# Graph-network kernel: in the plain neighbour sums the one-hot tile becomes the stationary operand and the gathered rows the moving one

## The chip, the cores and the metric

The kernel runs on one core of one Trainium2 chip, as one launch. The metric is the device time of that launch in microseconds (us), lower is better. The kernel before takes 14052.17 us (median of three runs, 14051.13 to 14052.46).

## The reference

Four graph layers run one after the other on 12500 nodes of 128 features and 200000 edges (`src`, `dst`, sorted by `dst`), all in float32. Each takes `h = relu(layernorm(x))` and adds its result to `x`.

```python
# layer 0: three SAGE steps
count = segment_sum(ones, dst);  inv = 1 / (count + 1)
for W, b in ((W0, b0), (W1, b1), (W2, b2)):
    agg = segment_sum(x[src], dst)
    x = relu(concatenate([x, agg * inv], -1) @ W + b)
# layer 1: graph attention over the same edges, then a feed-forward block
# layer 2: aggr = segment_sum(relu(h[src] + edge_attr), dst), then two matmuls with batch norms
# layer 3: x + segment_sum(x[src] + edge_attr, dst)
```

So the sum over neighbours `segment_sum(table[src], dst)` stands in the program five times beside the attention: three times in layer 0 (the first also counts), once with edge messages in layer 2, once in layer 3. The change concerns the four that gather plain rows, without edge messages.

## The kernel before

**Layout.** Features lie on the 128 partitions and nodes along the columns. `regionA`, `regionB` and `regionC` hold one such 128 x 12500 array each. The rows to be gathered lie in device memory as node-major tables (`rows_a`, `rows_b`).

**A pass.** `aggregate(net, tag, table, extra, follow)` makes one pass over all edges. They are cut into tiles of 128 edges; 8 tiles (GT) make a group, 16 tiles (HALF, two groups) a half, two halves an iteration, and there are 49 iterations (NIT), so 98 halves and 1568 tiles. In each half:

- GpSimd (POOL) issues 16 indirect DMAs, L761, one for each tile. Each brings 128 table rows to `work`, with an edge on each partition. There are two row buffers, one for each half; before it fills one again it waits for `summed` (L758), that is until TensorE is done with the half of the iteration before. It also waits for the indices of the iteration (`index_ready`, L753).
- VectorE (DVE) compares each edge's target, relative to its group's first node, with the numbers 0 to 79 (W = 80). This one instruction, L871, makes the half's one-hot tiles, 128 edges x 80 nodes each.
- TensorE (PE) multiplies, L823: for each tile the gathered rows (128 edges x 128 features) are stationary and the one-hot tile moves, so that the sum of a group stands in PSUM as 128 features x 80 nodes, in a bank of its own.
- VectorE adds this to 80 columns of `regionA` at the group's first node, L905, which it loads into a register (L896). In the counting pass the tile counts are summed too (L879, L828, L902).

```python
# aggregate, VectorE, one iteration i (before)
stage_index(net, following, following % 2).then_inc(index_ready, 1)
for h in range(S):
    add(i, h)
    if follow and h == S - 1:
        due_chunks(net, dve, i, i + 1, lambda c: follow.vector(dve, c), ...)
    compare(dve.snap(i + 1), h)
    messages(dve.snap(i + 1), h)      # does nothing in a plain pass
```

**What follows inside a pass.** The dense work behind a pass is done in 25 chunks of 500 nodes, and a chunk is worked off as soon as all its edges are in. `due_chunks` (L668) looks up in a table, after each iteration, which chunks have come due. TensorE, VectorE, ScalarE and SyncE work on a chunk together: `Sage` after the first and second pass (a matrix product, ReLU, turning the result into table rows), `Project` after the third (a matrix product, two layer norms, the attention's projection), `Finish` after the last (sums, turning, the store of the output). In `Project` VectorE's first instruction on a chunk is L1115, TensorE's first L1150 and its last L1164.

**Order.** Every engine runs its own instruction stream in the order written, and engines wait for each other on semaphores. VectorE and TensorE come to a due chunk behind the iteration's sums, and what stands behind the chunk in their streams waits for it. The passes and the stages between them follow one another; each stage ends with a barrier.

The changed places are the calls in `program`:

Of the kernel before, what the change touches and what calls it, by code (L numbers as in the profile page):

```python
# [19 lines left out]
ALU = mybir.AluOpType  # L20
# [3 lines left out]
N = 12500  # L24
E = 200000
D = 128
# [27 lines left out]
class Net:  # L54
# [22 lines left out]
    def sem(self, name):  # L77
        x = self.stage_ctx.enter_context(self.nc.semaphore(name))
        self.stage_sems.append(x)
        return x  # L80
# [70 lines left out]
def each_pair(eng, body):  # L151

    with eng.Fori(0, NIT // 2) as j:  # L153
        for k in range(2):
            body(eng.snap(j * 2 + k), k)
    body(NIT - 1, 0)
# [522 lines left out]
def aggregate(net, tag, table=None, extra=None, follow=None):  # L679
# [47 lines left out]
    with nc.Block() as block:  # L727
# [117 lines left out]
        def _(dve):  # L845
# [20 lines left out]
            with dve.Fori(0, R) as r:  # L866
# [42 lines left out]
                def all_added(count):  # L909

                    dve.wait_ge(added, count + 2 * GPH)
                    dve.sem_inc(moved, 1)
# [24 lines left out]
            if follow:  # L937
                due_chunks(net, dve, NIT - 1, None, lambda c: follow.vector(dve, c),
                           lambda: all_added(R * (NIT * 2 * GPH)))


class Sage:
# [1103 lines left out]
def program(nc, dram, out):  # L2046
    with ExitStack() as ctx:
        net = Net(nc, ctx, dram)
        allocate(net)
        for step in (  # L2050
                lambda: prepare(net),

                lambda: normalise(net, "n0", first=True, table=net.TA),
                lambda: aggregate(net, "agg0", net.TA, "count",
                                  Sage(net, "sage0", "L0_gnn_W0", "L0_gnn_b0", net.TB, first=True)),
                lambda: aggregate(net, "agg1", net.TB, None,
                                  Sage(net, "sage1", "L0_gnn_W1", "L0_gnn_b1", net.TA)),
                lambda: aggregate(net, "agg2", net.TA, None, Project(net, "project")),

                lambda: gat_pass(net),  # L2060
                lambda: gat_merge(net),
                lambda: gat_output(net),

                lambda: normalise(net, "n2", keep=True, table=net.TB),
                lambda: aggregate(net, "agg4", net.TB, "edges"),
                lambda: gin_output(net),

                lambda: normalise(net, "n3", table=net.TA),
                lambda: aggregate(net, "agg5", net.TA, None, Finish(net, "finish", out))):
            with net.stage():  # L2070
                step()

# [26 lines left out]
```

## Time and profile before

| what | value |
|---|---|
| runs: median (lowest to highest) | 14052.17 us (14051.13 to 14052.46) |
| the profiled execution: time, span | 14088.08 us, 14086.3 us |
| mean granted TensorE clock, share of full speed | 0.557 |
| busy: POOL, PE, DVE, ACT | 9587.0, 6508.1, 3370.9, 1062.0 us |
| plain passes: first gather to last gather's end | 308 to 2373, 2407 to 4450, 4479 to 6696, 12027 to 14064 us |

Times within the trace are us from the start of the span. "Busy" counts an engine's own work, not waits, branches, register loads or the issue of DMAs; an indirect DMA on POOL does count, since GpSimd builds its descriptors. A chain "x16" is 16 instructions that the view has merged into one row. A float32 matmul shows as two PE records.

### The profile page before, as it was taken

The page shows a single profiled execution, that of the slowest core. Times are in us where ns is not written, and L with a number is a line of the kernel's source. Part 1 is how long each engine was busy: PE and PEld are TensorE (multiplying, and loading weights), DVE is VectorE, ACT ScalarE, POOL GpSimd, SP SyncE. Part 2 cuts the span into 40 slices and gives each one's busy share as a digit, 9 for nine tenths or more (in the row PEclk, how much of TensorE's full clock was granted, in tenths as well). Part 3 has the DMA queues.
Part 4 walks back from the last instruction along what each step waited for, and adds up shares of the span by engine and source line. Part 5 has one row for each costly group of instructions (what it writes and reads, how often), then busy time and mean ns, then how long its engine had stood idle before and what let it go on. Part 6 is the DMA issues. An engine that isn't in the chain of part 4 may idle for free. (4 is left out here: it accounts for less than half of the span.)

```text
span 14086.3 us, 109679 instructions
## 1 busy us (share of the span) xinstructions
PE 6508.1 (46%) x30570; PEld 5501.5 (39%) x30571; DVE 3370.9 (24%) x6077; ACT 1062.0 (8%) x2079; POOL 9587.0 (68%) x9490
## 2 busy tenths in 40 slices
PE   3444443334333444444355554666666666333333
PEld 2333333333333232322244444336666663333333
DVE  4222222111111222222333333352122214111111
ACT  1000000000000000000111111140000002000000
POOL 1777776777776666667577777317777771677777
PEclk9555555555555555555566666585555557555555
DMA  3221221222222222222222222123333332222222
GB/s 95 53 53 52 53 53 49 53 53 54 53 54 50 59 61 61 61 60 63 47 55 54 54 55 55 59 83 99 93 95 95 95 95 81 69 59 60 60 60 57
DMA packets 502638, 904.96 MB, mean 64 GB/s; under 512 B 171985, under 2 KB 324470, under 8 KB 500896
## 3 DMA queue, kind: packets, MB, share of 16 engines
q0 software_dynamic: 301056, 623.59, 17.2%
q1 hardware_dynamic: 201412, 279.27, 6.0%
q8 instruction: 87, 1.43, 0.0%
q14 instruction: 83, 0.68, 0.0%
HBM read 795.34 MB, written 106.87 MB: 64 GB/s over the span
## 5 line engine op out<-in xcount | busy, mean ns | idle before, releaser
L761 POOL DMA_INDIRECT work<-rows_a,index x4704 | 4651.2, 989 | 1755.3 <-issue 1545.0
L823 PE MATMUL psum<-onehot,work 128*128 128x80 f32 x12544 | 2636.4, 405 | 4269.8 <-DMA work<-rows_a,index 3058.2
L823 PEld LDWEIGHTS psum<-onehot,work 128*128 128x128 f32 x12544 | 2551.9, 314 | 4373.9 <-issue 4373.9
L761 POOL DMA_INDIRECT work<-rows_b,index x3136 | 3200.8, 1021 | 1110.0 <-issue 1088.6
L1276 POOL DMA_INDIRECT regionC<-attention_rows,index x1568 | 1688.7, 1077 | 568.0 <-issue 477.6
L905 DVE TENSOR_TENSOR regionA<-regionA,psum 128x80 f32 x980 | 230.6, 235 | 4739.4 <-PE psum L823 4737.9
L823 PE MATMUL psum<-onehot,regionB 128*128 128x80 f32 x3136 | 717.1, 423 | 888.6 <-ACT regionB L742 888.6
L823 PEld LDWEIGHTS psum<-onehot,regionB 128*128 128x128 f32 x3136 | 688.1, 332 | 908.9 <-issue 908.9
L871 DVE TENSOR_TENSOR onehot<-rel_n,window 128x1280 f32<-128x1280 f32 x490 | 730.1, 1491 | 179.8 <-issue 175.2
L181 POOL COPY work<-regionB 128x500 f32 (+1 forms) x75 | 45.5, 606 | 1042.6 <-DVE regionB L644 1042.6
L834 PE MATMUL psum<-onehot,regionB 128*128 128x80 f32 x3136 | 709.7, 421 | 0.0
L834 PEld LDWEIGHTS psum<-onehot,regionB 128*128 128x128 f32 x3136 | 692.5, 333 | 0.0
L890 DVE TENSOR_TENSOR regionB<-work,regionB 128x2048 f32<-128x2048 f32 x98 | 224.8, 2293 | 1680.3 <-DMA work<-rows_b,index 1675.5
L1391 PE MATMUL psum<-ident,turn 128*128 128x128 f32 x49 | 23.0, 470 | 1053.2 <-ACT turn L1332 1053.2
L902 DVE TENSOR_TENSOR regionC<-regionC,psum 128x80 f32 x392 | 92.8, 237 | 1471.2 <-PE psum L828 1423.9
L1391 PEld LDWEIGHTS psum<-ident,turn 128*128 128x128 f32 x49 | 8.9, 181 | 1068.3 <-issue 1068.3
L742 ACT ACTIVATE regionB<-regionB 128x2048 f32<-128x2048 f32 x98 | 187.2, 1910 | 2052.2 <-DVE regionB L890 2052.2
L1004 ACT ACTIVATE turn<-psum,small 128x500 f32<-128x500 f32 x50 | 33.9, 677 | 4045.5 <-PE psum L990 4045.5
L879 DVE TENSOR_REDUCE regionC<-onehot 128x160 f32<-128x1280 f32 x98 | 225.2, 2298 | 3.4
L1609 DVE TENSOR_TENSOR regionC<-regionC 128x2048 f32<-128x2048 f32 x98 | 220.2, 2288 | 0.0
L1529 DVE TENSOR_TENSOR turn<-psum,small 128x128 f32<-128x128 f32 x49 | 14.3, 292 | 850.2 <-PE psum L1396 850.2
L1420 PE MATMUL psum<-turn,work 128*128 128x16 f32 x1568 | 212.7, 283 | 0.3 <-ACT work L1336 0.3
(327 smaller groups left out, 6818.7 us busy)
## 6 DMA issues: line engine op xcount, KB each, us to landing
regionB<-in_edge_attr SPq DMA_DIRECT2D x195, 512.0 KB, 4.2
work<-rows_a,index POOLq DMA_INDIRECT x4704, 2.5
work<-rows_b,index POOLq DMA_INDIRECT x3136, 2.5
regionC<-attention_rows,index POOLq DMA_INDIRECT x1568
x_transposed<-regionA SPq DMA_DIRECT2D x75, 250.0 KB, 6.5
rows_a<-regionC SPq DMA_DIRECT2D x50, 250.0 KB
h_transposed<-regionB SPq DMA_DIRECT2D x50, 250.0 KB, 2.4
regionB<-h_transposed SPq DMA_DIRECT2D x2, 6250.0 KB, 25.4
```

Source lines behind the costliest of these rows:

```text
L742: nc.scalar.activation(msgs[h], msgs[h], ACT.Relu).then_inc(relued[h], 1)
L761: pool.indirect_dma_start(rows3[h][:, t, :], None, table, bass.IndirectOffsetOnAxis(ap=net.index[:, k, h * ST + t:h * ST + t + 1], axis=0) ...
L823: last = nc.tensor.matmul(bank_of(h, q, 0), msgs3[h][:, t, 0:D], onehot[:, h * ST + t, :], start=(k == 0), stop=(k == GT - 1))
L834: last = nc.tensor.matmul(bank_of(h, q, 1), lhs, onehot[:, h * ST + t, :], start=(k == 0), stop=(k == GT - 1))
L871: nc.vector.tensor_tensor(onehot[:, h * ST:(h + 1) * ST, :], net.rel_n[:, bass.ds(i * 2 * HALF + h * ST, ST)].unsqueeze(2) .broadcast_to([ ...
L879: nc.vector.tensor_reduce(piles[h].rearrange("p (q w) -> p q w", w=W), onehot[:, h * ST:(h + 1) * ST, :].rearrange("p (q k) w -> p q w k", ...
L890: nc.vector.tensor_tensor(msgs[h], rows[h], attr[h], ALU.add).then_inc(message[h], 1)
L902: nc.vector.tensor_tensor(Cc[0:high[1], bass.ds(at, W)], Cc[0:high[1], bass.ds(at, W)], bank_of(h, q, 1), ALU.add)
L905: nc.vector.tensor_tensor(A[:, bass.ds(at, W)], A[:, bass.ds(at, W)], bank_of(h, q, 0), ALU.add).then_inc(added, 1)
L1276: pool.indirect_dma_start(ring[s][:, t, :], None, net.XH, bass.IndirectOffsetOnAxis(ap=net.index[:, k, t:t + 1], axis=0)).then_inc(gathere ...
L1420: m = T.matmul(bank(4)[:, q * 16:(q + 1) * 16], flipped[:, q * P:(q + 1) * P], blocks[:, q // 2 * 16:q // 2 * 16 + 16], start=True, stop=True)
L1609: V.tensor_tensor(by_head, by_head, x[:, :, D:D + H].unsqueeze(3) .broadcast_to([P, HALF, H, C]), ALU.mult).then_inc(message[h], 1)
```

## The change

The four plain passes now call a new function, `plain_pass`. The pass with edge messages and the attention stay as they are.

- TensorE: for each tile the one-hot tile (128 edges x 80 nodes) is stationary and the gathered rows (128 edges x 128 features) move. A group's sum now stands in PSUM as 80 nodes x 128 features, so it has to be turned.
- VectorE copies the two sums of a half from PSUM to SBUF in one instruction (80 x 256, `hold`, L1074).
- TensorE turns them back with two transposes (`lift`, L1014), behind the sums of the next half.
- VectorE adds them to `regionA` (`add`, L1081) one half later than before.
- VectorE's order is now: copy, compare for the next iteration, add of the half before, and so on; the due chunks come at the end of an iteration, one iteration later than before. POOL waits for `packed`, which TensorE raises when the sums of a half are done.

```diff
+def plain_pass(net, tag, table, follow, count=False):
...
+                        pool.wait_ge(packed[h], n + 1)
...
+                def sums_of(n, h):
+                    pe.wait_ge(piled[h], n + 1)
+                    pe.wait_ge(gathered[h], n * 16 * HALF + 16 * HALF)
+                    pe.wait_ge(held[h], n + 1)
+                    for q in range(GPH):
+                        for t in range(q * GT, (q + 1) * GT):
+                            m = T.matmul(bank(h)[0:W, q * D:(q + 1) * D], onehot[h][:, t, :], rows[h][:, t, :],
+                                         start=(t == q * GT), stop=(t == q * GT + GT - 1))
+                        if count:
+                            m = T.matmul(bank(h)[:, 256 + q * W:256 + (q + 1) * W], net.ones[:, :],
+                                         piles[h][:, q * W:(q + 1) * W], start=True, stop=True)
+                    m.then_inc(packed[h], 1)
+
+                def lift(n, h):
+                    pe.wait_ge(held[h], n + 2)
+                    pe.wait_ge(added, n * G + h * GPH + GPH)
+                    for q in range(GPH):
+                        t = T.transpose(bank(2 + h)[:, q * W:(q + 1) * W], staged[h][:, q * D:(q + 1) * D],
+                                        net.ident[0:W, 0:W])
+                    t.then_inc(turned[h], 1)
...
+                with pe.Fori(0, NIT - 1) as j:
+                    n = pe.snap(r * NIT + j)
+                    following = pe.snap(r * NIT + j + 1)
+                    sums_of(following, 0)
+                    lift(n, 1)
+                    sums_of(following, 1)
+                    lift(following, 0)
+                    due_chunks(net, pe, j, j + 1, lambda c: follow.tensor(pe, c))
+                lift(pe.snap(r * NIT + (NIT - 1)), 1)
...
+                def hold(i, n, h):
+                    at = bases(i, h) if count else None
+                    dve.wait_ge(packed[h], n + 2)
+                    dve.wait_ge(turned[h], n + 1)
+                    for q in range(GPH if count else 0):
+                        dve.wait_ge(counted, n * G + h * GPH + q + 1)
+                        V.tensor_tensor(Cc[:, bass.ds(at[q], W)], Cc[:, bass.ds(at[q], W)],
+                                        bank(h)[:, 256 + q * W:256 + (q + 1) * W], ALU.add).then_inc(counted, 1)
+                    V.tensor_copy(staged[h], bank(h)[0:W, 0:2 * D]).then_inc(held[h], 1)
+
+                def add(i, n, h):
+                    at = bases(i, h)
+                    dve.wait_ge(turned[h], n + 2)
+                    for q in range(GPH):
+                        dve.wait_ge(added, n * G + G + h * GPH + q)
+                        V.tensor_tensor(A[:, bass.ds(at[q], W)], A[:, bass.ds(at[q], W)],
+                                        bank(2 + h)[:, q * W:(q + 1) * W], ALU.add).then_inc(added, 1)
...
+                def turn(i, n, before=None, more=True):
+                    if more:
+                        following = 1 if before is None else dve.snap(i + 1)
+                        stage_index(net, following, 1 if before is None else following % 2).then_inc(index_ready, 1)
+                    hold(i, n, 0)
+                    if more:
+                        compare(following, dve.snap(n + 1), 0)
+                    if before:
+                        add(*before, 1)
+                    hold(i, n, 1)
+                    if more:
+                        compare(following, dve.snap(n + 1), 1)
+                    add(i, n, 0)
...
+                with dve.Fori(0, NIT - 2) as j:
+                    n = dve.snap(r * NIT + j)
+                    turn(dve.snap(j + 1), dve.snap(n + 1), (j, n))
+                    due_chunks(net, dve, j, j + 1, lambda c: follow.vector(dve, c),
+                               lambda: all_added((r * NIT + j) * G + G))
...
-                lambda: aggregate(net, "agg2", net.TA, None, Project(net, "project")),
+                lambda: plain_pass(net, "agg2", net.TA, Project(net, "project")),
```

The other three calls change in the same way; the first passes `count=True`.

The first place is VectorE's stream in the third pass, from the last sum of an iteration to the first instruction on a due chunk. `due` is the table of due chunks, L1115 is the chunk's first instruction. Before:

```order
L905 TENSOR_TENSOR regionA<-regionA,psum 128x80
L670 ISA
L670 TENSOR_LOAD due
L670 ISA x2
L671 ISA
L671 TENSOR_LOAD due
L671 ISA x2
L911 REGISTER_ALU
L674 COMPARE_AND_BRANCH
L675 UNCONDITIONAL_BRANCH
L675 ISA
L1115 TENSOR_TENSOR regionA<-regionA,regionC 128x500
```

Now the same engine's stream at the same place, from the copy of an iteration's last half (the chunk's first instruction, now L1301, follows behind the same loads of `due`):

```order
L1074 COPY regionC<-psum 80x256
L1050 ISA
L1050 TENSOR_TENSOR onehot<-rel_n,window 128x1280
L1061 ISA
L1061 TENSOR_LOAD base_now
L1080 ISA
L1081 ISA
L1081 TENSOR_TENSOR regionA<-regionA,psum 128x80
L1080 REGISTER_ALU
L1081 ISA
L1081 TENSOR_TENSOR regionA<-regionA,psum 128x80
L670 REGISTER_ALU
```

A copy, a compare and two additions now stand between the end of TensorE's sums and the due check; before, it was one addition (the other ran while TensorE summed), and the compare stood behind the chunk.

The second place is TensorE's stream in the same pass, an iteration up to its due check. Before, the four groups of an iteration, each behind a wait for the additions:

```order
L815 ISA
L820 ISA
L823 MATMUL psum<-onehot,work 128x80 x8
L820 REGISTER_ALU
L823 MATMUL psum<-onehot,work 128x80 x8
L820 REGISTER_ALU
L823 MATMUL psum<-onehot,work 128x80 x8
L820 REGISTER_ALU
L823 MATMUL psum<-onehot,work 128x80 x8
L839 COMPARE_AND_BRANCH
L670 ISA
```

Now (the first operand named is the moving one):

```order
L999 ISA
L1003 MATMUL psum<-work,onehot 80x128 x16
L1012 ISA
L1014 MATMUL psum<-ident,regionC 128x80 x2
L1003 MATMUL psum<-work,onehot 80x128 x16
L1011 REGISTER_ALU
L1012 ISA
L1014 MATMUL psum<-ident,regionC 128x80 x2
L670 ISA
L670 TENSOR_LOAD due
```

The 32 matmuls of an iteration remain, with their operands exchanged, and two transposes stand behind each half. POOL's stream keeps its 32 indirect DMAs for an iteration and its two kinds of waits.

## Rows read from the trace of the kernel before

**Rows 1.** The page's head: span and instructions.
```profile
span 14086.3 us, 109679 instructions
```

**Rows 2.** The costliest group: busy us, mean ns; idle time before, releaser.
```profile
L761 POOL DMA_INDIRECT work<-rows_a,index x4704 | 4651.2, 989 | 1755.3 <-issue 1545.0
```

**Rows 3.** The plain passes: length; busy PE, PEld, DVE, ACT, POOL; PEclk; DMA.
```profile
308.00:2373.00 2065.00, 875.12 (x3684) 789.89 (x3684) 562.66 (x684) 43.97 (x72) 1563.40 (x1568) 0.51 0.20 53
2407.00:4450.00 2043.00, 797.86 (x3296) 713.12 (x3296) 221.31 (x367) 43.97 (x72) 1536.54 (x1568) 0.51 0.20 53
4479.00:6696.00 2217.00, 923.01 (x3684) 644.41 (x3684) 462.04 (x545) 135.86 (x240) 1552.74 (x1568) 0.56 0.22 60
12027.00:14064.00 2037.00, 718.76 (x3200) 691.41 (x3200) 251.81 (x415) 14.06 (x24) 1535.05 (x1568) 0.50 0.22 60
```

**Rows 4.** All instructions of L761: ns minimum, median, maximum.
```profile
L761 POOL DMA_INDIRECT work<-rows_a,index x4704: 939/945/2258, 308.3 to 14062.6; - x196
```

**Rows 5.** Timeline of a half in the last pass: start, length, engine, line.
```profile
13003.47 7.11 PE L823 MATMUL psum<-onehot,work 128*128 128x80 f32 x32 [13.71 <-DMA work<-rows_a,index]
...
13010.81 0.24 DVE L905 TENSOR_TENSOR regionA<-regionA,psum 128x80 f32 x1 [3.15 <-PE psum L823]
13010.82 0.94 POOL L761 DMA_INDIRECT work<-rows_a,index  x1 [0.31 <-PE psum L823]
13011.03 1.49 DVE L871 TENSOR_TENSOR onehot<-rel_n,window 128x1280 f32<-128x1280 f32 x1
13012.06 1.28 POOL L761 DMA_INDIRECT work<-rows_a,index  x1 [0.30 <-issue]
```

**Rows 6.** POOL's waits in the third pass: total us, times, longest.
```profile
POOL work L761 <- PE psum L823: 185.3, 65, 9.0
```

**Rows 7.** POOL's waits in the second pass.
```profile
POOL work L761 <- PE psum L823: 21.3, 70, 0.3
```

**Rows 8.** Timeline of the third pass around a due chunk.
```profile
5200.10 7.11 PE L823 MATMUL psum<-onehot,work 128*128 128x80 f32 x32 [13.28 <-DMA work<-rows_a,index]
...
5207.43 0.24 DVE L905 TENSOR_TENSOR regionA<-regionA,psum 128x80 f32 x1 [3.17 <-PE psum L823]
5209.35 0.68 DVE L1115 TENSOR_TENSOR regionA<-regionA,regionC  x1 [1.68 <-issue]
...
5237.87 2.18 PE L1161 MATMUL psum<-weights,turn 128*125 128x136 f32 x8 [5.97 <-ACT turn L1187]
...
5241.64 1.84 PE L1164 MATMUL psum<-turn,weights 128*8 128x500 f32 x2
5243.41 7.40 PE L823 MATMUL psum<-onehot,work 128*128 128x80 f32 x64
...
5247.69 1.49 DVE L871 TENSOR_TENSOR onehot<-rel_n,window 128x1280 f32<-128x1280 f32 x1
5248.05 1.95 POOL L761 DMA_INDIRECT work<-rows_a,index  x1 [8.96 <-PE psum L823]
```

**Rows 9.** Stretches of that chunk, columns as in rows 3.
```profile
5237.80:5240.00 2.20, 2.13 (x9) 2.13 (x10) 0.56 (x2) 0.01 (x1) 1.29 (x1) 0.50 0.20 52
...
5245.00:5247.00 2.00, 2.00 (x21) 2.00 (x19) 0.24 (x1) 0.26 (x1) 0.00 (x0) 1.00 0.12 31
```

**Rows 10.** VectorE's copies, whole span: busy us, mean ns.
```profile
L1929 DVE COPY regionA<-psum 128x500 f32 x24 | 16.3, 679 | 56.2 <-PE psum L1980 56.2
L626 DVE COPY work<-regionC 125x512 f32 x18 | 7.5, 419 | 0.0
...
L1106 DVE COPY weights<-psum 128x128 f32<-128x128 f32 x1 | 0.3, 283 | 0.0
```

**Rows 11.** Timeline of the end of the first pass.
```profile
2380.86 3.62 PE L823 MATMUL psum<-onehot,work 128*128 128x80 f32 x16
...
2385.28 0.23 DVE L905 TENSOR_TENSOR regionA<-regionA,psum 128x80 f32 x1
...
2387.17 3.28 DVE L977 RECIPROCAL regionC<-regionC  x1 [1.30 <-issue]
```

More of the change, by code:

```diff
@@ L2053, in program @@
                 lambda: normalise(net, "n0", first=True, table=net.TA),
[L2054 to L2057, printed above, removed]
-                lambda: aggregate(net, "agg2", net.TA, None, Project(net, "project")),
+                lambda: plain_pass(net, "agg0", net.TA,
+                                   Sage(net, "sage0", "L0_gnn_W0", "L0_gnn_b0", net.TB, first=True), count=True),
+                lambda: plain_pass(net, "agg1", net.TB,
+                                   Sage(net, "sage1", "L0_gnn_W1", "L0_gnn_b1", net.TA)),
+                lambda: plain_pass(net, "agg2", net.TA, Project(net, "project")),
                 lambda: gat_pass(net),
@@ L2068, in program @@
                 lambda: normalise(net, "n3", table=net.TA),
-                lambda: aggregate(net, "agg5", net.TA, None, Finish(net, "finish", out))):
+                lambda: plain_pass(net, "agg5", net.TA, Finish(net, "finish", out))):
             with net.stage():
```

105 lines of the change are left out of this document (added).

## Prediction

> **What bounds the kernel now.** I read the page first. The span is 14086.3 us [rows 1]; the profiled execution took 14088.08 us, 36 us (0.26%) over the median of the runs, 14052.17. I make the sum against the profiled time and carry the difference over to the median. The costliest group is the gathers on POOL [rows 2], so I went to the four plain passes in the view of stretches. There POOL is busy for 1535 to 1563 of 2037 to 2217 us, TensorE for under half, VectorE for a tenth to a quarter [rows 3]. POOL's busy time misleads, though: in the timeline one gather starts 1.25 us behind the other, 0.95 of work and 0.30 in which it waits for nothing that the profile shows [rows 5], and 1568 x 1.25 = 1960 us is nearly the whole pass. So a plain pass lasts as long as POOL's stream of gathers, and the change removes none of them. Two things lengthen the stream, and the change can touch only these.
>
> First, stretched gathers. The shortest take 0.94 us, the median 0.945, the longest 2.26 [rows 4]. Against 1568 x 0.945 = 1482 us POOL is busy 81.6, 54.7, 70.9 and 53.2 us too long in the four passes [rows 3], 260 us together, or 0.66 us for each of the 4 x 98 compares. The reader sees the cause in the timeline: the gather that starts under the compare L871 (13011.03 to 13012.52) takes 1.28 us, and it ends 0.82 us behind the compare's end. A gather whose start meets an addition from PSUM (L905 at 13010.81) takes 0.94 as ever [rows 5].
>
> By the Trainium skill (SBUF — State Buffer, Who interferes with whom) a VectorE instruction with two SBUF inputs contends with a GpSimd instruction that reads SBUF, and one with at most one SBUF input outside the 2-port modes does not. The trace agrees, by the 1.28 and the 0.94 us.
>
> Second, waits for TensorE. In the second pass POOL's waits that are put down to TensorE are 21.3 us in 70, 0.3 each, which is the usual gap [rows 7]. In the third they are 185.3 us in 65, the longest 9.0 [rows 6]: 185.3 - 65 x 0.3 = 166 us lost, 6.9 for each of the 24 chunks that come due inside the loop. The timeline shows one of them: sums end at 5207.21, VectorE begins the chunk at 5209.35, TensorE ends it at 5243.48, then does the half that had long been gathered, and POOL, which waits for that half's buffer, goes on at 5248.05 after 8.96 us [rows 8]. The Project chunk is longer than the slack of about one iteration.
>
> **TensorE's new sums: nothing.** Per pass 1568 matmuls stay. Before, 128 weight columns and 80 moving: 16 records in 3.62 us and 32 in 7.11 [rows 5, 11], so (7.11 - 3.62) / 16 = 0.218 us each. If moving columns set this, a record with 136 would take 0.37 and eight 2.97; the eight with 125 weight and 136 moving columns take 2.18 [rows 8], which includes their lead and tail. Both are at the lower clock level: the granted clock was 0.50, that is 1.2 GHz, under the eight [rows 9] and 0.50 to 0.51 in the passes of the others [rows 3]. So the larger of the two widths sets the record, 128 before and 128 after. I take 7.1 us a half as before; ends: 4.4 (80 columns alone) and 11.4 (1.6 times).
>
> By the Trainium skill (TensorE: Matmul & The Clock Gate, Back-to-back issue gap) the isolated spacing of matmuls grows with the moving columns, which speaks against the change; by it the half would take 1.6 times as long, by the rows it stays.
>
> **The added copies and transposes.** Two copies per iteration of 256 columns from PSUM. Copies of 128 and 500 from PSUM take 0.283 and 0.679 us [rows 10], so this one about 0.42. 98 per pass lie under POOL's gathers; VectorE is idle for three quarters of the pass [rows 3]. Does the copy itself hold gathers up, as the compare does? The trace has none beside a gather. Copies of 500 from PSUM take 0.679, of 512 from SBUF 0.419 [rows 10], so those from PSUM don't run in the quick way, and additions from PSUM hold nothing [rows 5]: I take nothing; the other end is a hold of 0.42 for each. The transposes (two per half, under 1 us) lie in TensorE's idle time, as do the added waits: POOL's wait for `packed` falls at the same point as that for `summed`. Index and one-hot tiles are ready by then as before.
>
> **The due chunk starts later: +51 us.** Before, VectorE's last addition starts 0.22 us after the sums' end, and the chunk 1.92 behind that [rows 8]. Now copy (0.42), compare (1.49 [rows 5]) and one addition (0.24) stand ahead of that last addition, with 0.1 for the semaphore between the two: 0.42 + 1.49 + 0.24 + 0.1 = 2.25, less the little by which neighbours overlap, 2.2 us later. Everything in the chunk and the resumption of POOL follow it, since the slack is used up: each of the waits of 6.9 us becomes 9.1. The chunks now come one iteration later, so the last of the 24 (due after iteration 46) meets no further gather: its wait of 7 goes from POOL to the sums of the last iteration, which start late by about as much. 23 x 2.2 = 51 us. Ends: 0, if other work hides it, and 3.0 each, 69. In the other passes the chunks are short enough that POOL didn't wait [rows 7], and 2.2 us more won't change that: a gathered half can be 10 us late first.
>
> **The ends of the passes: +16 us.** After the last sums there is now the copy (0.42), two additions for the first half (0.6), an empty due check (1.7 [rows 8]), the turn and two additions for the second (1.2), where before the addition came at once and the chunk 1.9 later [rows 11]. That is about 4 us on the path that ends each of four passes; ends 3 and 6.
>
> **The compares move: -33 us.** What a compare costs depends on its place between two gather starts, and the place repeats, since the last gather's landing, the sums' 7.1 us and the compare follow one another. In the last pass the compare starts 0.21 us after a gather and costs the next 1.28 - 0.94 = 0.34 [rows 5]. Behind a copy instead of the addition it starts 0.1 to 0.2 later, so about 0.5. The second half's compare, which now waits behind the due check, moves to the same place. Where a chunk makes the sums late, the place is arbitrary: by the same rows a compare costs its distance from the last gather start plus 0.13, which over 1.25 us is 0.75 on the mean; with the few that hold two, 0.8. So: last pass 98 x 0.5 = 49; second and third, with a quarter of the halves behind chunks, 73 x 0.5 + 25 x 0.8 = 57 each; the first, where two counting additions come first and the place is unknown, 64 (0.65). 227 against 260. Ends: 0.34 everywhere, 133 (-127); 0.8 everywhere, 314 (+54).
>
> **Sum.** 51 + 16 - 33 = +34 us: 14122 in a profiled execution like this one, 14086 against the median. A measurement of this kernel tells about 0.2% (28 us) from no change, and the forecast lies just above that. Its own range, with chunk and ends at their bounds and the compares 30 us either way, is 14040 to 14130.
>
> **Rivals.**
> - *TensorE's half grows 1.6 times, to 11.4 us.* For it: the wider moving operand; against it: the eight records [rows 8]. The chunk would start 4.3 us later still, and the half after it, now 3.7 us [rows 8] at a granted clock of 1.00, that is 2.4 GHz [rows 9], end 2.2 later: 23 x 6.5 = 150, and 4.3 at each pass's end, 17: about 14250. 6 in 100.
> - *The copy holds gathers like the compare.* Against it: its rate [rows 10] and the additions from PSUM [rows 5]; for it: no row has this very case. The copy touches the compare, so it lengthens each hold by up to 0.42: 392 x 0.42 = 165, at about 14250. 6 in 100. By the Trainium skill (SBUF — State Buffer, Who interferes with whom) copies can enter the 2-port modes that lock GpSimd out.
> - *Faster: the compares land better.* The place is each half's compare, the price 39 us for each 0.1 us of the mean stretch (392 compares). At 0.49 us it balances the other two terms, below 0.42 the kernel is faster by over 0.2%; at 0.34 everywhere it gives 51 + 16 - 127 = -60, 13992. For it: the last pass's place; against it: the copy moves the compare towards the next gather. 12 in 100.
> - *Nothing to be seen: the later chunk is hidden*, for instance because the compare that stood behind the chunk is gone from there. Against it: TensorE went from the chunk straight to its sums, and that compare was not waited for [rows 8]. 16 - 33 = -17, 14035. 10 in 100.
>
> **Chances.** The forecast has 66 in 100: 38 slower by over 0.2%, 27 within, 1 faster. The two slow rivals add 12 to slower. The faster one splits 7 to 5 between faster and within, the hidden one 2 to 8. Slower 0.50, within 0.40, faster 0.10. The range, 14020 to 14165, leaves out the two slow rivals and the far end of the faster one.
>
> **What would show it.** PE: 32 records of a half in 7.1 us still. VectorE: the copy near 0.42 us; gathers that start under it 0.94. POOL: waits for TensorE in the third pass near 220 us instead of 185, none elsewhere; its busy time in the passes down by some 30 us in all, most in the first; the end of each pass 4 us longer. I am wrong if the chunk's first instruction does not come 2 us later behind the sums, or if the compares' places spread otherwise than I think; the latter alone can turn the sign.

## The result: 0.7% slower, three times the forecast

| what | before | after |
|---|---|---|
| median of 8 runs (lowest to highest) | 14054.1 us (14047.3 to 14065.6) | 14153.98 us (14143.1 to 14167.5) |
| the profiled execution, span | 14086.3 us | 14178.1 us |
| mean granted TensorE clock | 0.557 | 0.618 |

The ratio is 1.0071, with a 95% interval of 1.006 to 1.0082. The forecast was 34 us more; it became 100 us (92 between the two profiled spans). The sign and the outer range (14020 to 14165) held; the forecast's own range (14040 to 14130) did not. Three of the sum's terms did not come out, and a step taken as unchanged did change.

The page of the kernel after, its costliest groups (busy us, mean ns, idle time before):

```profile
L982 POOL DMA_INDIRECT work<-rows_a,index x4704 | 4717.3, 1003 | 1748.7 <-issue 1734.7
L1003 PE MATMUL psum<-work,onehot 128*80 128x128 f32 x12544 | 2199.3, 356 | 4554.6 <-issue 2541.7
...
L1074 DVE COPY regionC<-psum 80x256 f32<-80x256 f32 x294 | 123.7, 421 | 4673.6 <-PE psum L1003 4673.6
...
L1050 DVE TENSOR_TENSOR onehot<-rel_n,window 128x1280 f32<-128x1280 f32 x392 | 579.1, 1478 | 4.5 <-issue 4.5
```

The mean gather grew from 989 ns [rows 2] to 1003. The copy takes 0.421 us, as worked out. The stretches of the four plain passes, kernel after, columns as in [rows 3]:

```profile
310.00:2383.00 2073.00, 682.42 (x3876) 605.56 (x3876) 602.86 (x779) 43.97 (x72) 1571.72 (x1568) 0.65 0.20 53
2418.00:4500.00 2082.00, 680.55 (x3488) 602.98 (x3488) 251.20 (x462) 43.97 (x72) 1578.58 (x1568) 0.64 0.20 52
4532.00:6777.00 2245.00, 884.06 (x3837) 615.23 (x3838) 490.89 (x637) 134.28 (x236) 1587.20 (x1568) 0.61 0.22 59
12094.00:14153.00 2059.00, 632.40 (x3392) 611.38 (x3392) 281.62 (x510) 14.08 (x24) 1557.56 (x1568) 0.60 0.22 59
```

Two things are to be seen. POOL's busy time over the four is 6295.1 us against 6187.7 [rows 3]: 107 us more, where 33 less were forecast. And the granted clock is 0.60 to 0.65 instead of 0.50 to 0.56, with TensorE busy for less time although it has two more instructions for each half.

**The halves.** Timeline of the last pass, kernel after, TensorE and what follows it:

```profile
12999.73 5.24 PE L1003 MATMUL psum<-work,onehot 128*80 128x128 f32 x32 [11.14 <-DMA work<-rows_a,index]
...
13005.09 0.42 DVE L1074 COPY regionC<-psum 80x256 f32<-80x256 f32 x1 [17.48 <-PE psum L1003]
13005.43 1.48 DVE L1050 TENSOR_TENSOR onehot<-rel_n,window 128x1280 f32<-128x1280 f32 x1
13005.87 1.85 POOL L982 DMA_INDIRECT work<-rows_a,index  x1 [0.30 <-issue]
...
13020.62 5.02 PE L1003 MATMUL psum<-work,onehot 128*80 128x128 f32 x32 [15.51 <-issue]
...
13026.01 1.48 DVE L1050 TENSOR_TENSOR onehot<-rel_n,window 128x1280 f32<-128x1280 f32 x1
13026.77 1.53 POOL L982 DMA_INDIRECT work<-rows_a,index  x1 [0.30 <-issue]
...
13041.16 6.67 PE L1003 MATMUL psum<-work,onehot 128*80 128x128 f32 x32 [15.39 <-DMA work<-rows_a,index]
...
13048.62 1.97 POOL L982 DMA_INDIRECT work<-rows_a,index  x1 [0.30 <-issue]
```

A half is no longer 7.11 us [rows 5] but 5.24, 5.02, 6.67, another length each time. Stretches inside the first of these halves (columns as in [rows 3]) show why:

```profile
12999.80:13001.00 1.20, 1.20 (x6) 1.20 (x7) 0.00 (x0) 0.00 (x0) 0.90 (x2) 0.50 0.22 55
...
13002.00:13003.00 1.00, 1.00 (x7) 1.00 (x6) 0.00 (x0) 0.00 (x0) 0.89 (x1) 0.57 0.25 66
13003.00:13004.00 1.00, 1.00 (x11) 1.00 (x10) 0.00 (x0) 0.00 (x0) 0.70 (x2) 1.00 0.20 57
```

It begins at 1.2 GHz (0.50), after 11 us of idleness, and rises to 2.4 GHz (1.00) on the way. In the kernel before, the half of [rows 5] is still at 0.50 at its end:

```profile
13009.00:13010.50 1.50, 1.50 (x8) 1.37 (x7) 0.00 (x0) 0.00 (x0) 1.20 (x2) 0.50 0.16 46
```

The half behind the due chunk shown below (at 5350.49) runs at 1.00 and takes 3.72 us, as one did before (3.7 in [rows 8, 9]):

```profile
5350.60:5354.00 3.40, 3.40 (x32) 3.40 (x33) 0.00 (x0) 1.59 (x4) 0.00 (x0) 1.00 0.06 16
```

So a record costs the same as before at the same clock; what changed is how long a half stays at the lower level.

**A due chunk.** Timeline of the third pass, kernel after, to set beside [rows 8]:

```profile
5307.31 6.29 PE L1003 MATMUL psum<-work,onehot 128*80 128x128 f32 x32 [14.26 <-issue]
...
5313.63 0.42 DVE L1074 COPY regionC<-psum 80x256 f32<-80x256 f32 x1 [18.27 <-PE psum L1003]
5313.97 1.48 DVE L1050 TENSOR_TENSOR onehot<-rel_n,window 128x1280 f32<-128x1280 f32 x1
5315.37 0.61 DVE L1081 TENSOR_TENSOR regionA<-regionA,psum 128x80 f32 x2
5317.64 0.68 DVE L1301 TENSOR_TENSOR regionA<-regionA,regionC  x1 [1.67 <-issue]
5317.83 1.32 POOL L982 DMA_INDIRECT work<-rows_a,index  x1 [0.31 <-issue]
...
5348.98 1.59 PE L1350 MATMUL psum<-turn,weights 128*8 128x500 f32 x2
...
5350.49 3.72 PE L1003 MATMUL psum<-work,onehot 128*80 128x128 f32 x32
...
5355.01 1.97 POOL L982 DMA_INDIRECT work<-rows_a,index  x1 [6.24 <-issue]
```

The sums end at 5313.60 and the chunk begins 4.04 us behind, where it was 2.14 [rows 8]: the copy, the compare and the additions stand where they were expected. The chunk's first instruction, which has two SBUF inputs like the compare, also holds a gather: the one at 5317.83 takes 1.32 us. Yet POOL waits no longer than before. Its waits in the third pass, kernel after (total us, times, longest):

```profile
POOL work L982 <- issue: 683.1, 1547, 31.7
POOL work L982 <- DVE index L161: 5.5, 18, 0.3
POOL work L982 <- PE psum L1003: 0.9, 3, 0.3
```

The view puts nearly all of them to "issue" now, so the row on TensorE can't be set beside [rows 6]; the sum of all can. The other row of before:

```profile
POOL work L761 <- issue: 508.5, 1503, 29.8
```

Less 0.3 for each of 1568 gathers (470.4) and the one wait ahead of the pass (29.8 and 31.7), 508.5 + 185.3 leaves 193.6 us before, and 683.1 + 5.5 + 0.9 leaves 187.4 after. Forecast was 51 us more; it is 6 less.

**The end of a pass.** Timeline of the last one, kernel after:

```profile
14156.01 5.63 PE L1003 MATMUL psum<-work,onehot 128*80 128x128 f32 x32 [14.97 <-issue]
...
14161.68 0.42 DVE L1074 COPY regionC<-psum 80x256 f32<-80x256 f32 x1 [19.23 <-PE psum L1003]
...
14165.30 0.61 DVE L1081 TENSOR_TENSOR regionA<-regionA,psum 128x80 f32 x2 [2.21 <-issue]
...
14167.60 0.68 DVE L2211 TENSOR_TENSOR regionA<-regionA,regionB  x1 [1.32 <-issue]
```

From the sums' end to the chunk it is 5.96 us; the same rows of before give 2.1, so 3.8 more. But the last half is 1.5 us shorter. From the last gather to the next stage's first (to the end of the span after the last pass) the four ends grew 1.5, 2.0, 4.7 and 2.1: 10 us, not 16.

So 107 - 6 + 10 = 111 us in the plain passes. The two profiled spans differ by 92, as stages that the change doesn't touch took some 18 us less in this execution; the medians differ by 100.

### The profile page after: what moved, and what is told of

It reads as the page before. It is cut to its first block and busy times, and to the rows that moved or that the text cites. A ratio compares the mean times of both kernels' runs of the same rounds, so it can differ in the third digit from the quotient of the medians.

```text
span 14178.1 us, 109213 instructions
## 1 busy us (share of the span) xinstructions
PE 6074.9 (43%) x31354; PEld 5094.0 (36%) x31355; DVE 3508.0 (25%) x6469; ACT 1062.1 (7%) x2079; POOL 9688.6 (68%) x9490
## 5 line engine op out<-in xcount | busy, mean ns | idle before, releaser
L982 POOL DMA_INDIRECT work<-rows_a,index x4704 | 4717.3, 1003 | 1748.7 <-issue 1734.7
L1003 PE MATMUL psum<-work,onehot 128*80 128x128 f32 x12544 | 2199.3, 356 | 4554.6 <-issue 2541.7
L1003 PEld LDWEIGHTS psum<-work,onehot 128*80 128x80 f32 x12544 | 2096.2, 210 | 4639.8 <-issue 2656.7
L761 POOL DMA_INDIRECT work<-rows_b,index x1568 | 1657.9, 1057 | 562.3 <-issue 562.3
L982 POOL DMA_INDIRECT work<-rows_b,index x1568 | 1578.9, 1007 | 538.2 <-issue 537.3
L1074 DVE COPY regionC<-psum 80x256 f32<-80x256 f32 x294 | 123.7, 421 | 4673.6 <-PE psum L1003 4673.6
L1050 DVE TENSOR_TENSOR onehot<-rel_n,window 128x1280 f32<-128x1280 f32 x392 | 579.1, 1478 | 4.5 <-issue 4.5
L1072 DVE TENSOR_TENSOR regionC<-regionC,psum 128x80 f32 x196 | 46.7, 238 | 1353.8 <-PE psum L1006 1340.6
L1175 PE MATMUL psum<-regionB,weights 128*128 x100 | 101.2, 1116 | 397.8 <-DVE regionA L1165 397.8
```

The lines of the kernel that those rows point to most:

```text
L761: pool.indirect_dma_start(rows3[h][:, t, :], None, table, bass.IndirectOffsetOnAxis(ap=net.index[:, k, h * ST + t:h * ST + t + 1], axis=0) ...
L982: pool.indirect_dma_start(rows[h][:, t, :], None, table, bass.IndirectOffsetOnAxis(ap=net.index[:, k, h * HALF + t:h * HALF + t + 1], axis ...
L1003: m = T.matmul(bank(h)[0:W, q * D:(q + 1) * D], onehot[h][:, t, :], rows[h][:, t, :], start=(t == q * GT), stop=(t == q * GT + GT - 1))
L1050: V.tensor_tensor(onehot[h], net.rel_n[:, bass.ds(i * 2 * HALF + h * HALF, HALF)].unsqueeze(2) .broadcast_to([P, HALF, W]), net.window[:, ...
L1074: V.tensor_copy(staged[h], bank(h)[0:W, 0:2 * D]).then_inc(held[h], 1)
L1175: net.nc.tensor.matmul(dense(net, 0), self.w[:, 0:D], net.col(net.B, c), start=True, stop=False)
```

## Experiments

After the result there were three questions: does the exchange of operands raise the clock, or the new order of the work; what became of the later chunk; and why do the compares cost gathers 107 us more. Each kernel ran beside the kernel before on the same chip, in three sets. The table sets their terms side by side, so that the texts below need not. **Stretch** is POOL's busy time in the four plain passes less 6272 x 0.945 = 5927 us; **waits** is POOL's waits in the third pass, worked out as above; **ends** is the growth of the four ends. These three come from one trace of each kernel and are set against the one trace of the kernel before. The kernel before took 14054.1 us beside the kernel after, 14068.92 beside the first four of the experiments after it (operands_only, order_only, compare_first, window_in_psum) and 14058.34 beside the other three; **beyond before** is the difference from that, and two kernels are set against each other by it.

| kernel | median us | beyond before | ratio (95%) | clock | stretch | waits | ends |
|---|---|---|---|---|---|---|---|
| before | 14054 to 14069 | | | 0.557 | 261 | 194 | |
| after | 14153.98 | +100 | 1.0071 (1.006 to 1.0082) | 0.618 | 368 | 187 | +10 |
| operands_only | 14037.08 | -32 | 0.9976 (0.9966 to 0.9987) | 0.622 | 281 | 137 | -9 |
| order_only | 14140.66 | +72 | 1.0049 (1.0036 to 1.0063) | 0.557 | 288 | 209 | +17 |
| compare_first | 14104.25 | +35 | 1.0023 (1.0014 to 1.0032) | 0.621 | 275 | 202 | +12 |
| copy_waited | 14095.87 | +38 | 1.003 (1.0018 to 1.0042) | 0.629 | 311 | 181 | +13 |
| window_in_psum | 13835.77 | -233 | 0.9833 (0.982 to 0.9847) | 0.629 | 12 | 194 | +13 |
| before_window_psum | 13867.37 | -191 | 0.9865 (0.985 to 0.988) | 0.558 | 76 | 194 | +1 |
| window_both | 13748.05 | -310 | 0.9782 (0.9769 to 0.9795) | 0.631 | 11 | 204 | +13 |

The three terms' growth gives the measured difference within 15 us in each row (compare_first: 14 + 8 + 12 = 34, measured 35; operands_only: 20 - 57 - 9 = -46, measured -32), but for window_both, which also changes another pass.

The stretch can be divided further, gather by gather, by what VectorE did when a slow gather began (us beyond 0.945 each, four passes together). A gather can begin under a compare; it can begin ahead of one and still be held until the compare is over; or it can meet one of a chunk's own instructions, like the one at 5317.83 above.

| kernel | began under a compare | began ahead of it, held | met a chunk's instruction |
|---|---|---|---|
| before | 248 | 0 | 13 |
| after | 272 | 61 | 36 |
| operands_only | 265 | 0 | 24 |
| order_only | 261 | 0 | 35 |
| compare_first | 277 | 0 | 7 |
| copy_waited | 280 | 0 | 40 |
| window_in_psum | 0 | 0 | 22 |

In the last five rows the sum lies 8 to 10 us above the stretch of the first table, as an undisturbed gather takes about 0.0015 us less than 0.945 in those traces. After the change 25, 61 and 23 us came on top of before: the 107.

**The operands alone (operands_only).** The kernel before, with the two operands exchanged in the plain passes and nothing else moved. It leaves out the turning, so its sums do not reach the places where the next steps read them.

```diff
-    last = nc.tensor.matmul(bank_of(h, q, 0),
-                            msgs3[h][:, t, 0:D], onehot[:, h * ST + t, :],
+    last = nc.tensor.matmul(swapped(h, q, D),
+                            onehot[:, h * ST + t, :], msgs3[h][:, t, 0:D],
...
-    nc.vector.tensor_tensor(A[:, bass.ds(at, W)], A[:, bass.ds(at, W)], bank_of(h, q, 0), ALU.add)
+    nc.vector.tensor_tensor(A[0:W, bass.ds(at, W)], A[0:W, bass.ds(at, W)], swapped(h, q, W), ALU.add)
```

> The kernel before with the two operands of the plain passes' matmuls exchanged and nothing else: no copy, no turning; VectorE adds an 80 x 80 piece of the unturned sum, so the layers' results are left wrong in this kernel and only its time counts. Theory A (the exchange by itself lets TensorE's granted clock rise inside a half, so that halves take 5 to 7 us instead of always 7.1, and the compares come at arbitrary places between two gather starts): granted clock about 0.6 in the passes, halves of 5.0 to 6.7 us, POOL's gathers stretched by 300 to 340 us in the four passes instead of 260, the waits in the third pass 120 to 140 us instead of 166, in all 14060 to 14100 us. Theory B (the new order, with its transposes, raises the clock and moves the compares): clock 0.51, halves 7.1 us, stretch 260, as before, 14054 us.

The stretches of its second and last pass:

```profile
2391.00:4444.00 2053.00, 683.99 (x3296) 601.46 (x3296) 220.58 (x367) 43.97 (x72) 1548.02 (x1568) 0.62 0.19 53
...
11966.00:14018.00 2052.00, 600.80 (x3200) 572.55 (x3200) 251.08 (x415) 14.06 (x24) 1547.57 (x1568) 0.62 0.21 59
```

As many records as before (x3296, x3200 in [rows 3]) run at 0.62 instead of 0.51 and 0.50. In the first pass, whose rows to be gathered are those of the kernel before, it is 0.66 instead of 0.51. So it is the exchange that raises the clock. With it go 57 us less of waits: the half ahead of a chunk takes 5.9 us on the mean (7.0 before), the time from a chunk's first instruction to TensorE's next sums 31.9 (33.1 before), and POOL has 19 waits of 5.5 us instead of 23 of 7.1. The stretch grew by 20 us, less than expected, and the kernel came out faster than expected, and faster than before.

**The order alone (order_only).** The kernel after, with the operands as before; each half's copy and two more matmuls (with the identity) remain.

```diff
-    m = T.matmul(bank(h)[0:W, q * D:(q + 1) * D], onehot[h][:, t, :], rows[h][:, t, :],
+    m = T.matmul(bank(h)[:, q * W:(q + 1) * W], rows[h][:, t, :], onehot[h][:, t, :],
...
-    V.tensor_copy(staged[h], bank(h)[0:W, 0:2 * D]).then_inc(held[h], 1)
+    V.tensor_copy(staged[h], bank(h)[:, 0:2 * W]).then_inc(held[h], 1)
```

> The changed kernel with its order, its copies (160 columns on 128 partitions instead of 256 on 80) and its additions one half later, but with the rows stationary as before; in place of the transposes TensorE multiplies the copied sums by the identity. Theory A (the exchange raises the clock): halves 7.1 us, clock near 0.51; then the prediction's own terms should be seen here: the chunk starts 2.2 us later and POOL's waits in the third pass grow from 166 to about 210 us, the compares have fixed places and the stretch is 200 to 260 us; 14070 to 14120 us. Theory B (the order raises the clock and scatters the compares): clock 0.6, waits about 160, stretch 350 to 380, about 14150 us.

```profile
2364.00:4435.00 2071.00, 880.89 (x3680) 796.32 (x3680) 242.92 (x462) 43.92 (x72) 1564.91 (x1568) 0.51 0.18 53
...
12034.00:14102.00 2068.00, 799.82 (x3584) 773.40 (x3584) 273.48 (x510) 14.04 (x24) 1566.65 (x1568) 0.50 0.20 59
```

The clock is that of before (0.51, 0.50), with halves of 7.1 us. This is the kernel that the prediction had in mind, and its ends are what was forecast (+17 for 16). The waits are not: +15 instead of +51. The trace's chunks say why. The chunk begins 3.94 us behind the sums (median; 2.14 before), 1.8 later, but POOL stops 33.3 us behind them on the mean instead of 32.5, and its mean wait grows by 1.0 only, from 7.1 (23 waits) to 8.1 (22). Between the half's start and POOL's stop its gathers are stretched by 0.64 us more than before. About 0.4 of that lies under compares: the one that stood behind the chunk, where POOL waited anyhow, now stands ahead of it, where POOL runs. The rest met the chunk's own instructions. So of the 1.8 us, some 0.6 to 0.7 turned from a wait into stretched gathers. One wait fell away, as forecast.

The stretch is 288, where theory A had 200 to 260 and the prediction 227. In the second and the last pass all halves take 7.1 us, and the places do repeat, but not where they were expected: 52 and 47 of the 98 compares begin 1.13 to 1.25 us behind a gather's start, just ahead of the next one, which they then hold longest.

**The compare ahead of the copy (compare_first).** In the kernel after, a gather can be held that starts ahead of the compare. Timeline, last pass, kernel after:

```profile
12939.26 0.42 DVE L1074 COPY regionC<-psum 80x256 f32<-80x256 f32 x1 [17.87 <-PE psum L1003]
12939.49 2.41 POOL L982 DMA_INDIRECT work<-rows_a,index  x1 [0.30 <-PE psum L1003]
12939.60 1.48 DVE L1050 TENSOR_TENSOR onehot<-rel_n,window 128x1280 f32<-128x1280 f32 x1
```

By [rows 5] a gather that has begun before the compare gets through in 0.94. Here one that began 0.11 us ahead takes 2.41 and ends 0.82 behind the compare's end. Over the trace, of 35 gathers that began less than 0.2 us ahead 32 are held; in the kernel before, of 123 that began less than 0.25 ahead, none. In this kernel the compare waits for the sums itself, and the copy follows it (the second half in the same way):

```diff
+    dve.wait_ge(packed[h], n + 1)
     V.tensor_tensor(onehot[h], net.rel_n[...], ..., ALU.is_equal).then_inc(onehot_ready[h], 1)
...
-    hold(i, n, 0)
     if more:
         compare(following, dve.snap(n + 1), 0)
+    hold(i, n, 0)
```

> The changed kernel with each half's compare ahead of the copy instead of behind it. If a compare that stands ready behind a copy holds also gathers that started up to 0.2 us ahead of its own start (as the trace of the changed kernel suggests), the stretch falls from 375 us to what arbitrary places give without that, 0.75 to 0.87 us each, 295 to 340 us: 14075 to 14125 us. If the place of the compares alone makes the 375 us, it stays: 14154 us. The copy comes 1.5 us later, which nothing should wait for.

The stretch falls by 93 us to 275, near that of before, and of 16 gathers that began up to 0.25 us ahead of the compare none is held. Gathers that met a chunk's own instructions fell from 36 to 7 us, too; POOL comes earlier to the chunk's wait, and the waits are 15 us longer than in the kernel after. The kernel is 65 us better than after, and still 0.2% slower than before.

**The compare sent only when the copy is done (copy_waited).** That could still be the compare's earlier place. This kernel keeps the order of after, copy first, and makes VectorE wait for the end of its own copy before the compare is issued (the second half in the same way, with `held[1]`).

```diff
     hold(i, n, 0)
     if more:
+        dve.wait_ge(held[0], n + 2)
         compare(following, dve.snap(n + 1), 0)
```

> The changed kernel, order untouched, but VectorE waits for its own copy's semaphore before it issues the compare behind it, so that the compare is not in VectorE's queue while the copy runs. Theory C (a compare that stands ready behind a copy keeps GpSimd out from then on, so that gathers that start up to 0.25 us ahead of its recorded start are held too): no gather that starts ahead of the compare is held any more, and the stretch in the four passes falls from 375 us to 270 to 330; 14070 to 14120 us. Theory D (the stretch is a matter of where the compares fall, and running the compare first only moved them): a compare 0.1 to 0.2 us later still meets gathers at scattered places, and the stretch stays at 350 to 400 us; 14150 us or more.

Timeline of its last pass:

```profile
13031.74 0.42 DVE L1074 COPY regionC<-psum 80x256 f32<-80x256 f32 x1 [17.66 <-PE psum L1003]
13032.16 0.94 POOL L982 DMA_INDIRECT work<-rows_a,index  x1 [0.30 <-issue]
13032.31 1.49 DVE L1050 TENSOR_TENSOR onehot<-rel_n,window 128x1280 f32<-128x1280 f32 x1 [0.16 <-DVE regionC L1074]
13033.41 1.22 POOL L982 DMA_INDIRECT work<-rows_a,index  x1 [0.30 <-issue]
```

The gather that began 0.15 us ahead takes 0.94, and so do all 47 that began up to 0.25 ahead. A wait was added to VectorE, the compare begins later, and the kernel is 62 us better than after; the stretch fell by 57. The copy itself holds nothing: 118 gathers began under one here, and none took more than 0.95. So in the kernel after it is the compare, standing ready behind the copy, that holds them from before its recorded start. The 36 us between this stretch and that of compare_first are gathers that met a chunk's own instructions (40 for 7); under the compares the two are alike (280 and 277).

By the Trainium skill (SBUF — State Buffer, Who interferes with whom) issue order decides which of the two engines blocks the other. The rows of the kernel after agree if a compare that stands ready behind a running copy counts as issued: the held gather began 0.11 us ahead by the records, but 0.23 behind the copy's start. Those of order_only do not (below).

**One input of the compare in PSUM (window_in_psum).** The compare's second input, the 80 numbers, moves to a PSUM bank; the two halves' turned sums share another bank to make room, for which `lift` waits for more of the additions.

```diff
+    lifted = [bank(2)[:, h * 2 * W:(h + 1) * 2 * W] for h in range(2)]
+    window = bank(3)[:, 0:W]
...
-    net.window[:, :].unsqueeze(1).broadcast_to([P, HALF, W]),
+    window.unsqueeze(1).broadcast_to([P, HALF, W]),
```

> The changed kernel with the 80 numbers that the compare reads kept in PSUM instead of SBUF, so that the compare has one SBUF input; the two halves' turned sums share one PSUM bank to make room. If the two SBUF inputs of the compare are what holds the gathers up (375 us of stretch in the four passes): gathers of 0.94 us everywhere, compares still near 1.5 us, 375 us less, 13760 to 13800 us. If the compare holds gathers up whatever its inputs, or its output does: 14150 us as the changed kernel.

Its page (busy us, mean ns, idle time before):

```profile
L984 POOL DMA_INDIRECT work<-rows_a,index x4704 | 4458.1, 948 | 1757.8 <-issue 1748.0
```

Its timeline in the last pass, a compare with the gather that starts under it:

```profile
13013.49 1.47 DVE L1052 TENSOR_TENSOR onehot<-rel_n,psum 128x1280 f32<-128x1280 f32 x1
13014.22 0.94 POOL L984 DMA_INDIRECT work<-rows_a,index  x1 [0.30 <-issue]
```

The gather starts 0.73 us into the compare and takes 0.94; in the kernel after, the one that starts 0.76 into the compare at 13026.01 takes 1.53. The mean gather is 948 ns, and the stretch is 12 us instead of 368. Of 447 gathers that began under a compare none took more than 0.953 us. So what the compares cost came from their second SBUF input; the little that is left are gathers that met a chunk's own instructions. The kernel is 333 us better than after; 10 of the 356 us of stretch went to waits (+7) and ends (+3). Expected was more, by some 40 to 80 us.

By the Trainium skill (SBUF — State Buffer, Who interferes with whom) a VectorE instruction with at most one SBUF input, outside the 2-port modes, does not contend with GpSimd; the trace agrees, by the 0.94 us.

**The same in the kernel before (before_window_psum).** With the old operands and order, in the three passes that have a PSUM bank to spare.

```diff
+    window = net.psum[:, 6 * 512:6 * 512 + W] if free else net.window[:, :]
...
-    net.window[:, :].unsqueeze(1).broadcast_to([P, ST, W]),
+    window.unsqueeze(1).broadcast_to([P, ST, W]),
```

> The kernel before, with the 80 numbers of the compare in PSUM in the first, second and last pass (in the third no bank is free). If the compare's second SBUF input is the whole cause of the stretch there too: 83, 57 and 55 us less in the three passes, 195 us in all, 13850 to 13880 us. If the gain of the same step on the changed kernel came from its own scattered compares alone, less: 100 us or under.

It takes 191 us off the kernel before, and its stretch is 185 us smaller; what remains, 76, is nearly all in the third pass (71), which was left as it was. So most of the gain (191 of 233 us) is to be had without the change of operands. What the change adds is room: with sums of both groups in one bank, the third pass has a bank free for the numbers as well.

**Both, and the edge-message pass (window_both).** window_in_psum, with the same edit in the pass with edge messages.

```diff
 def aggregate(net, tag, table, extra, follow):
...
+    window = net.psum[:, 6 * 512:6 * 512 + W]
...
-    net.window[:, :].unsqueeze(1).broadcast_to([P, ST, W]),
+    window.unsqueeze(1).broadcast_to([P, ST, W]),
```

> The changed kernel with the compare's 80 numbers in PSUM in the four plain passes and in the pass with edge messages as well. Against the kernel with the four passes alone (13836 us) the compares of the fifth pass should no longer hold gathers: its stretch is 178 us, of which the two-input message addition keeps the greater part, so 20 to 55 us less: 13780 to 13815 us. If the gathers there are then held by the message addition instead, 13836 us.

That pass in window_in_psum (columns as in [rows 3]):

```profile
9289.00:11460.00 2171.00, 1351.67 (x6208) 1331.57 (x6208) 459.04 (x632) 185.28 (x97) 1657.89 (x1568) 0.50 0.29 95
```

And the same pass in window_both:

```profile
9272.00:11379.00 2107.00, 1351.37 (x6208) 1331.46 (x6208) 458.80 (x632) 185.24 (x97) 1586.91 (x1568) 0.50 0.33 97
```

POOL is busy 71 us less there and the pass is 64 us shorter, more than expected. At 13748.05 us this is the best version: 2.2% faster than before and 2.9% faster than after.

## Why the prediction was right in sign and wrong in size

- **What bounds the kernel: right.** A plain pass lasts as long as POOL's stream, and stretched gathers, waits and ends account for the difference within 15 us in every kernel of the table but window_both, where another pass changed as well.
- **"TensorE's new sums: nothing": wrong.** The step read the cost of a record at one clock and took the clock as given. The cost is right (3.7 us a half at 1.00 with either order of operands), the clock is not: 0.60 to 0.65 in the passes instead of 0.50 to 0.56, by the exchange alone (operands_only 0.622, order_only 0.557). What it took as "7.1 us a half as before" was 5.0 to 6.7 us where no chunk had just run. The rival of 1.6 times is out.
- **Copies and transposes hold nothing themselves: right** by copy_waited; the copy's 0.42 us too. What was overlooked is the instruction behind the copy.
- **"+51" for the later chunk: wrong, -6.** The step that failed is "Everything in the chunk and the resumption of POOL follow it". The chunk did begin 1.9 us later behind the sums (2.2 forecast). But the half ahead of it was 0.9 us shorter on the mean (6.1 for 7.0) and the chunk 0.2, and POOL came 0.6 us later to its wait, held by the compare that now stands ahead of the chunk and by the chunk's own instructions. The mean wait stayed where it was (7.1 and 7.2), and one of 23 fell away. With halves of 7.1 (order_only) it was +15.
- **"+16" for the ends: right in its path, 10 in all.** The path grew by 3.8 us for the 4 forecast; the shorter last half gave part of it back. With halves of 7.1 it was 17.
- **"-33" for the compares: wrong in sign, +107, and it is what made the forecast too small.** Two costs had no term in the sum. A compare that stands ready behind the copy holds gathers that began ahead of it, 61 us; taking that away won 57 (copy_waited). A chunk's own instructions now meet more gathers, 23 us more. Under the compares themselves, where 33 less were forecast, it is 25 more (272 for 248). The step that failed there is that "the place repeats" and that the copy moves it by 0.1 to 0.2. It was read off one half: the last pass paid (1535.05 - 1482) / 98 = 0.54 us a compare before, not the 0.34 of [rows 5]. With halves of 7.1 (order_only) the places do repeat, at a dearer spot; with halves that vary they spread, in the second pass over the whole distance between two gathers. In the last pass after the change 0.5 us a compare was forecast and (1557.56 - 1482) / 98 = 0.77 measured, of which 0.58 under compares.

Had the waits risen as forecast, the kernel would have been slower by another 57 us: the sum was near because two errors, in waits and in compares, partly cancelled. The sign was luck as well. The term that was to make the kernel slower came out at -6, and with -33 for the compares as forecast the sum would have been about -29, faster; what made it slower is the term that was forecast to make it faster. The prediction named this as a sign of being wrong: compares whose places spread otherwise than it thought. The faster rival rested on the compares' place too; the point from which it decides was 0.49 us of mean stretch, and the measured mean is 368 / 392 = 0.94.

What stays open: why the clock rises with the operands exchanged, when the number of records and their pace at one clock are the same (each now moves 128 columns over 80 stationary ones instead of 80 over 128); and why the compare behind the copy of order_only holds nothing. That copy takes 0.33 us (128 x 160), the compare stands ready behind it too, and of 78 gathers that began less than 0.2 us ahead none was held:

```profile
13051.74 0.33 DVE L1074 COPY regionC<-psum 128x160 f32<-128x160 f32 x1 [17.73 <-PE psum L1003]
13051.98 1.48 DVE L1050 TENSOR_TENSOR onehot<-rel_n,window 128x1280 f32<-128x1280 f32 x1
13052.08 2.20 POOL L982 DMA_INDIRECT work<-rows_a,index  x1 [0.30 <-PE psum L1003]
```

Here the gather that is held begins behind the compare, as in the kernel before. A copy of another length in the kernel after was not tried.

## What to carry to other kernels

When an engine's instruction holds another's up, first look for an operand that can lie elsewhere: 80 numbers moved to PSUM were worth 333 us here, while moving the instruction about was worth 65 at most. When an edit changes what TensorE loads and what moves, treat the granted clock as a term of the sum, with its own bounds, and follow the length of its stretches to whatever starts behind them. And where a step is delayed ahead of a wait, ask what the waiting engine does meanwhile: a wait that doesn't grow may have become slower work in front of it.

## What the runs showed of the hardware

- With 80 stationary and 128 moving columns the granted clock in the plain passes was 0.60 to 0.66 (after, operands_only), with 128 and 80 it was 0.50 to 0.56 (before, order_only).
- A compare of two SBUF inputs that stood ready behind a 0.42 us copy kept out gathers that began up to 0.2 us ahead of its recorded start (32 of 35). With the wait for the copy's end none was (0 of 47 that began up to 0.25 us ahead), and behind a copy of 0.33 us none either (0 of 78).
- With one input in PSUM the compare took 1.473 us on the mean and no gather paid for it; the mean gather was 948 ns, against 1003.
- A chunk's instruction with two SBUF inputs (0.68 us) held a gather that began 0.19 us behind its start: 1.32 us instead of 0.94.
